# Cross-attention: the third head's plain scores issued behind the sums of values

### What is the reference?

```python
B, C, L = (4, 64, 256)                 # the core sees 16 pairs of token tiles as (x1, x2)
q = proj(x1t, Wq, bq)
k = proj(x2t, Wk, bk)
v = proj(x2t, Wv, bv)
scores = jnp.einsum('bhqd,bhkd->bhqk', q, k) / jnp.sqrt(D_HEAD)
attn = jax.nn.softmax(scores, axis=-1)
out = jnp.einsum('bhqk,bhkd->bhqd', attn, v)
...
x = _layernorm(x + _L0_xattn_ref(x, ctx_2048, ...))
```

### What does the change do?

One line changes its place in TensorE's order of issue. `sum_keys()`, the sums of exp times values, now comes before `scores(2)`, the plain scores of the third head, which thereby stand directly before `scores_t(0, 1)`, `scores(3)` and `scores_t(1, 1)`. No other engine's program changes.

```diff
                 if not drain and more:
                     project(i, j + 2)
                 max_rows()
+                sum_keys()
                 scores(2)
-                sum_keys()
                 scores_t(0, 1)
                 scores(3)
                 scores_t(1, 1)
```

### What does the profiler show before the change?

The page is one execution under the profiler, slowest core; times in us unless marked ns, Lnnn a source line. Parts: engine busy times, 40 slices in busy tenths (PEclk is TensorE's granted clock), DMA queues, the critical chain, the costliest instruction groups (busy, mean ns, idle before and its releaser), DMA issues. The chain is left out here.

```text
span 1460.9 us, 21533 instructions
## 1 busy us (share of the span) xinstructions
PE 1126.8 (77%) x6675; PEld 648.2 (44%) x6690; DVE 969.8 (66%) x1870; ACT 620.0 (42%) x1262; POOL 600.6 (41%) x551
## 2 busy tenths in 40 slices
PE   6999999999699999999736767478998211129995
PEld 2463654636444545444325555335555100015553
DVE  3426354363379999999768888568898588881223
ACT  3425334253278888887515556423434211101110
POOL 2314223142345544554137777434453355551000
PEclk9999999999789999999859999889999555559998
DMA  7000000000200000000030000000000000000001
GB/s 307 2 0 0 0 0 0 0 0 0 100 9 9 7 7 7 4 7 5 1 122 1 0 0 1 1 0 2 0 0 1 19 17 9 12 1 0 0 1 58
DMA packets 9742, 25.96 MB, mean 18 GB/s; under 512 B 1760, under 2 KB 4448, under 8 KB 8800
## 3 DMA queue, kind: packets, MB, share of 16 engines
q1 hardware_dynamic: 9120, 21.97, 4.1%
q10 hardware_dynamic: 576, 3.41, 0.6%
HBM read 23.28 MB, written 2.10 MB: 17 GB/s over the span
## 5 line engine op out<-in xcount | busy, mean ns | idle before, releaser
L813 DVE TENSOR_REDUCE b_nmax<-b_sp 128x2 f32<-128x512 f32 x256 | 169.0, 683 | 29.0 <-PE b_sp L582 28.1
L722 ACT ACTIVATE b_pt<-b_tp 128x512 f32<-128x512 f32 x256 | 139.1, 596 | 33.0 <-PE b_tp L594 32.6
L434 DVE TENSOR_TENSOR a_t<-a_proj,a_cosT 128x512 f32<-128x512 f32 x80 | 55.1, 689 | 114.6 <-ACT a_rot L370 114.3
L277 PE MATMUL a_proj<-a_xT,a_wq 128*128 x256 | 118.9, 602 | 0.0
L319 PE MATMUL a_accp<-a_wo,a_og 128*128 128x256 f32 x512 | 118.2, 384 | 0.0
L779 POOL TENSOR_TENSOR b_lo_part<-b_hi,b_xlo_rows 128x512 f32<-128x512 bf16 x64 | 67.2, 1050 | 109.0 <-ACT b_hi L707 109.0
L410 POOL TENSOR_TENSOR a_qr<-a_t 128x512 f32<-128x512 f32 x64 | 81.1, 1267 | 61.9 <-DVE a_t L435 61.9
L319 PEld LDWEIGHTS a_accp<-a_wo,a_og 128*128 128x128 f32 x512 | 95.3, 190 | 23.6 <-issue 12.0
L1625 PE MATMUL e_tp<-ident,e_xs 128*128 128x128 f32 x32 | 8.9, 433 | 109.4 <-POOL e_xs L1674 109.4
L582 PE MATMUL b_sp<-b_qks 32*128 32x256 bf16 x512 | 85.3, 279 | 8.6 <-DVE b_nmax L813 7.4
L786 POOL TENSOR_TENSOR b_qks<-b_lo_part,b_xf 128x512 bf16<-128x512 f32 x64 | 82.1, 1282 | 13.3 <-POOL b_lo_part L779 10.5
(11 more groups left out here) (249 smaller groups left out, 2610.2 us busy)
## 6 DMA issues: line engine op xcount, KB each, us to landing
a_wq<-in_wqT SPq DMA_DIRECT2D x4, 512.0 KB, 8.8
a_wo<-in_woT SPq DMA_DIRECT2D x1, 2048.0 KB, 13.9
X<-in_x SPq DMA_DIRECT2D x1, 2048.0 KB, 21.9
b_cs<-in_ctx SPq DMA_DIRECT2D x16, 128.0 KB, 2.1
e_v<-in_ctxT SPq DMA_DIRECT2D x8, 256.0 KB, 2.9
out<-X SPq DMA_DIRECT2D x1, 2048.0 KB, 7.0
a_xT<-in_xT SPq DMA_DIRECT2D x1, 1536.0 KB, 17.7
f_zq_in<-in_zq_in SPq DMA_DIRECT2D x1, 1408.0 KB, 7.1
```

The costliest lines, as they stand in the source:

```text
L277: ins = nc.tensor.matmul(ps[:, :], w[:, kt, e0:e0 + DH], xT[:, kt, ds(i * ST_TOK, ST_TOK)], start=(kt == 0), stop=(kt == KT - 1))
L722: nc.scalar.activation(pt[:, j % 2, hh, :, :].rearrange("p k n -> p (k n)"), tp[hh % 2][:, :], ACT.Exp, scale=float(DC) ** -0.5).then_inc( ...
L813: nc.vector.tensor_reduce(nmax[:, j % 2, n, :], sp_[n % 2][:, :].rearrange("p (q n) -> p q n", q=QT), AX.X, ALU.max, negate=True).then_inc ...
```

### What were the times without the change?

| | before |
|---|---|
| time, median of 3 runs | 1457.15 us (1454.36 to 1459.58) |
| the profiled execution's own time | 1462.68 us |
| span of the profile | 1460.9 us |
| TensorE busy, whole span | 77% |
| VectorE busy, whole span | 66% |
| ScalarE busy, whole span | 42% |
| GpSimd busy, whole span | 41% |
| plain scores, first and last start | 393.9 to 716.4 us |

### Did it help?

Run time stayed within half a per cent, up by 0.48%.

| | before | after |
|---|---|---|
| time, median of 11 runs | 1455.72 us (1452.29 to 1459.58) | 1462.34 us (1460.41 to 1465.89) |
| span of the profile | 1460.9 us | 1463.3 us |
| plain scores, first to last start | 393.9 to 716.4 us | 394.8 to 724.6 us |

The change makes the kernel slower: ratio 1.0048, 95% interval 1.0035 to 1.0061, or 6.6 us. The stretch with the plain scores grew by 7.3 us (329.8 against 322.5 us); the sublayers behind it vary by a few us from profile to profile, which is why the spans differ by less.

A forecast was written before the change was run, and what follows sets the result against it. It took the gain to be bounded by VectorE's idle time, about 15 us over the stretch, and counted a third to a half, 0.1 us a unit, some 6 us: 1451 us, range 1441 to 1461.

The forecast's parts named there:

- both TensorE and VectorE full, at 95 of 100 us: Cross-attention stretch, about 325 us, 64 units: both engines busy 95 of 100 us, so neither has slack by its share alone.
- "about 0.3 us" for TensorE's walk: TensorE in each unit: third head's scores overlap three other pairs, so its pass gets about 0.3 us shorter, 19 us over 64 units.
- the 0.1 us that the forecast put as the net: Gain per unit, a third to a half of VectorE's idle time (about 15 us over the stretch); some 6 us in all.
- VectorE loses about 0.15 us inside such a unit: VectorE's third and fourth maxima: loss of about 0.15 us after the fourth runs straight on; none where VectorE is late anyway.
- a new wait of 0.4 us: VectorE before the third maximum: its scores come about 1 us later, near 562.5 us, so it waits 0.4 us.
- waited for its own scores: VectorE before the fourth maximum: it was said to wait 0.24 us for its scores, and then to run straight on.
- VectorE gets back what TensorE won: Start of the next unit: VectorE regains TensorE's saving wherever it had waited, bounded by its idle 13.8 us in 290.
- The way to the other side: VectorE's chain into the next unit gets tighter, 0.15 us of new wait stays in most units: 10 us more, 1467 us; slower, chance 0.23.

### Why was the prediction wrong?

It forecast 1451 us, 6 us under the 1457 us then measured, and the kernel became 6.6 us slower (1455.72 to 1462.34 us). The main cause is the new wait: with the sums of values, 1.07 us, ahead of the third head's plain scores, VectorE, on whose in-order chain this stretch runs, stood idle before its third maximum, 0.25 to 0.50 us in four of eight units, 1.63 us in eight units where it had been nothing; eight units as a whole grew by 1.6 us (39.5 to 41.1). The second part is that the waits moved VectorE's small operations on SBUF into GpSimd's, which held them.

- **What bounds the stretch.** The forecast called both TensorE and VectorE full, at 95 of 100 us, and priced TensorE's time as if it were VectorE's wherever VectorE waits. VectorE's chain sets the pace. In 24 units it ran 235 instructions before and after; the 4.78 us that they took longer are 3.16 us of idle and 1.62 us of longer instructions. TensorE's time ahead of the transposed scores is worth little: with half of the sums left out of the kernel before, TensorE had 3.4 us less to do in eight units, and these became 0.7 us shorter (38.8 instead of 39.5 us at full clock); its wait for VectorE's rows of maxima (`b_qm`) rose from 17.2 to 35.0 us. A row for that wait stood in the profile before (41 waits in 290 us) and was not used.
- **The overlap came, its gain was over-counted.** The third head's scores do run beside the transposed ones. But the forecast's "about 0.3 us" for TensorE's walk let the fourth pair run for nothing. In the unit compared three pairs took 0.41 us before (562.43 to 562.84) and four took 0.57 us after (566.01 to 566.58); the last ended 2.77 us behind the first maximum before and 2.67 us after, 0.10 us earlier. In the unit behind it the transposed scores, which need `b_qm`, began 2.07 us behind the first maximum before (567.46 less 565.39) and 2.09 us after (572.15 less 570.06): nothing was won. The last of these matmuls, before and after:

```profile
562.57 0.27 PE L594 MATMUL b_tp<-b_qm,b_qks 32*128 32x256 bf16 x1
566.21 0.37 PE L594 MATMUL b_tp<-b_qm,b_qks 32*128 32x256 bf16 x2
```

The idle time before VectorE's first and fourth maximum did fall, from 1.27 to 0.56 us in eight units, 0.09 us a unit, about the 0.1 us that the forecast put as the net. That this was TensorE's gain is not shown: one of the waits that vanished (0.37 us, at 574.08 us before) stood behind a unit that had grown from 4.10 to 5.06 us, so VectorE simply came to it later.

- **The cost: the step that failed.** "VectorE loses about 0.15 us inside such a unit" was a new wait of 0.4 us, less 0.24 us that the fourth maximum "waited for its own scores". It did not wait: between the two maxima, from 562.60 to 563.01 us, VectorE ran the normalization, and no idle time stands before the fourth:

```profile
562.60 0.41 DVE L848 TENSOR_TENSOR b_onorm<-b_oc,b_rden 128x256 f32<-128x256 f32 x1
```

So nothing in that unit could absorb the delay. The 0.4 us itself was read well: it became 0.50 us. In the kernel before only two of eight units had an idle time before the fourth maximum, 0.52 us in all. The new wait was 1.63 us in eight units, 0.20 us for every unit.

- **The step that was missing: a delayed instruction can meet another engine's.** The normalization, behind the third maximum, takes 0.41 us free and took 0.87 us in the changed kernel in the unit that was compared, since the wait had pushed it past the start of GpSimd's product; the fourth maximum came 1.06 us later in its unit (0.58 us of it the later third maximum, 0.46 us the hold), not 0.15. With half of the sums put back behind the third head's scores the wait was almost gone, and yet the kernel took 1467.7 us beside 1458.6: a delay of 0.15 us let the normalization start 0.02 us behind GpSimd's product instead of 0.15 us ahead, and it took 1.30 us. With the changed order kept and only the normalization moved ahead of the third maximum, the kernel took 1461.0 us beside 1459.2 (ratio 1.0008, 0.9994 to 1.0022), though in 24 units of the middle only 1.95 of the 4.78 us came back.
- **"VectorE gets back what TensorE won" at the next unit's start: not in the unit compared.** The sums ended 2.16 us after the first maximum instead of 2.43, but ScalarE's copy of them stands behind a cast that ended 2.60 us after it in both kernels (562.67 less 560.07; 566.51 less 563.91), so the next matmuls of TensorE began 2.93 us after it in both (563.00; 566.84).

ScalarE after, start and us; the cast, and the copy behind it:

```profile
565.89 0.62 ACT L707 CAST b_hi<-b_xf 128x512 bf16<-128x512 f32 x1
566.42 0.37 ACT L714 COPY b_os<-b_pvp 128x256 f32<-128x256 f32 x1
```

Wait and hold are not fully told apart. With GpSimd's work cut until holds were 0.07 us in eight units (0.47 in the changed order), the change still cost 4.3 us (1443.0 to 1447.3 us); of 24 units' growth, 1.62 us were idle time and 1.20 us longer instructions, above all the normalization, which the wait had pushed beside GpSimd's copy. So the late scores are the cause that stays in every pair of orders; how much a hold adds depends on the phase between VectorE and GpSimd. The way to the other side that the forecast named, 0.15 us more in most units and 1467 us, was this mechanism, without the holds; the wait came in half of the units and was 0.25 to 0.50 us.

### What carries over to other kernels?

Before moving work ahead of a matmul, ask which engine waits for its result and what that engine does in the meantime: 0.3 us saved on an engine that then waits for another is worth little, and 0.2 us of delay on the engine whose chain sets the pace is paid in full. Before you call a gap between two instructions a wait, look at what the engine ran in it. Compare over a whole period of the pipeline, eight units here, not over one unit. Look at busy time too: where the same number of instructions takes longer, another engine holds them.

### What did the runs show of the hardware?

Some VectorE operations on SBUF are held by a GpSimd operation that began before them, and small ones are hit hardest for their size: the cast of 128x8 took 0.17 us free and up to 1.30 us, the subtraction 0.19 and up to 1.30, the normalization 0.41 and up to 1.30. Not every operation that reads SBUF is: the reciprocals took 0.49 to 0.55 us in all ten profiles, also where GpSimd had begun before them. The maxima, read from PSUM, took 0.68 us wherever GpSimd was. Which side loses is a matter of 0.15 us in the order of start. The sums over 24 units (occurrences, us, mean ns) show it, the kernel before first:

```profile
L824 DVE TENSOR_TENSOR b_maxw<-b_nmax,b_maxw 128x8 bf16<-128x8 f32 x25 | 12.9, 516 | 0.9
L848 DVE TENSOR_TENSOR b_onorm<-b_oc,b_rden 128x256 f32<-128x256 f32 x6 | 2.5, 412 | 0.0
L108 DVE TENSOR_SCALAR X<-b_sums,b_mv 128x256 f32 x6 | 2.2, 406 | 0.0
```

```profile
L824 DVE TENSOR_TENSOR b_maxw<-b_nmax,b_maxw 128x8 bf16<-128x8 f32 x25 | 10.2, 408 | 0.9
L108 DVE TENSOR_SCALAR X<-b_sums,b_mv 128x256 f32 x6 | 5.0, 880 | 0.0
L848 DVE TENSOR_TENSOR b_onorm<-b_oc,b_rden 128x256 f32<-128x256 f32 x6 | 3.9, 643 | 0.0
```

The change did not only add holds, it moved them: the subtraction and the cast were held less (516 to 408 ns, 470 to 416 ns), the normalization, the layer norm's scaling and the residual sum more (412 to 643, 406 to 880, 566 to 732 ns). The Trainium skill, page "SBUF — State Buffer", section "Who interferes with whom", states that VectorE operations with two SBUF inputs, or in a two-port mode, contend for a shared port pair with GpSimd (those with two inputs only while GpSimd's instruction reads SBUF), and that whichever issues first has it for the whole instruction. The traces agree, with the 1.30 us of the normalization behind and the 1.17 us of GpSimd's product behind it. By the same rule a reduction never contends; the maxima's 0.68 us agree.

Leaving out half of the sums also lowered the granted clock in this stretch, from 1.00 of full speed to 0.97 and 0.95 over 24 units, with short pieces at 1.2 GHz. Before the clock fell TensorE had not stood idle for long: in the eight units that took 42.5 us at a mean of 0.92 it was busy 37.6 us, and no idle time of it was over 0.6 us. With less work it lost a part of what the omission had given.
